# Softmax probabilities scaled by their reciprocal row sums on GpSimd, ahead of the transposes, instead of scaling the attention output on VectorE

## The chip, the cores and the metric

The kernel runs on one core of a Trainium2 chip. The metric is the device time of one execution in microseconds (us). The core has five engines with queues of their own, which meet only at semaphores: TensorE (PE in the rows; PEld is its weight load), VectorE (DVE), ScalarE (ACT), GpSimd (POOL) and SyncE (SP), which issues the DMAs.

## What is computed

A pre-norm transformer block on x of shape (4, 2048, 512) in float32: attention with 16 heads of 32 columns and a window of 128 keys to either side, then a linear layer with ternary weights and inputs rounded to integers.

```python
x = x + attention(layernorm(x))
x = x + ffn(layernorm(x))

# attention, per head
scores = einsum(q, k) * dh ** -0.5 + where(|i - j| <= 128, 0, -inf)
attn = softmax(scores)
out = einsum(attn, v); out = out @ wo.T + bo

# ffn
q_weight = sign(w) * (|w| > 0.5 * mean|w|)
i_scale = max|x| / 127
out = clip(round(x / i_scale), -128, 127) @ q_weight.T * mean|w| * i_scale + bias
```

## The kernel before

The 8192 rows are 64 blocks of 128, four blocks to a chunk, 16 chunks. The first stage (some 60 us) loads and splits the weights; the attention stage runs chunk by chunk; the last stage (from about 1640 us) does the ternary layer. The change lies in the attention stage.

A chunk has 16 slots (`SLOTS`). Slot s handles block q = s // 4 and group g = s % 4 of four heads (`HG = 4`). The four heads of slot n go through this chain:

- TensorE `score` (L951): the scores of each head against up to three key blocks, 384 columns, in a PSUM bank.
- VectorE `maximum` (L738): adds the mask, writes `probs`, takes the row maximum.
- ScalarE (L557): exponential of `probs` in place, with the row sum in `row_sum`.
- VectorE `invert` (L728): the reciprocals, `inv_sum`.
- In the next slot TensorE `turn` (L964): transposes the probabilities of each head, three 128x128 blocks, into one of two banks; ScalarE (`copy_even`, L543) and VectorE (`copy_odd`, L724) copy them to `probs_t`.
- TensorE `attend` (L981) at the end of that slot: probabilities times v, four heads side by side, in `o_bank`.
- VectorE `normalise` (L745): output times reciprocals, into `att`.

The output lies transposed, with head and column on the partitions and rows on the free axis, so the reciprocals have to lie so too. For that GpSimd's `repeat` (L455) copies `inv_sum` 32 times for each head into `spread`, TensorE transposes `spread` behind head 3 (L968), and the last `copy_odd` takes the 128 extra columns with it to `probs_t`.

TensorE's queue in a slot is written out by hand: transposes of heads 0 and 1 of the slot before; in slots 2 to 5 the four transposes of an X unit (L897); the scores of this slot; transposes of heads 2 and 3 and of `spread`; one unit of projection work (Q, K, V, or O, twelve products of 512 columns, L886 to L888); `attend` of the slot before. `PLAN` says which unit a slot has:

```python
PLAN = {0: ["Q2"], 1: ["Q3"], 2: ["X0", "O"], 3: ["X1", "V0"], 4: ["X2", "V1"], 5: ["X3", "K0"], 6: ["O"],
        7: ["K1"], 8: ["K2"], 9: ["K3"], 10: ["O"], 11: ["V2"], 12: ["V3"], 13: ["Q0"], 14: ["O"], 15: ["Q1"]}
```

The unit's PSUM bank is drained by ScalarE for Q and K and by VectorE for V (`finish`, L642) and O (`finish_out`, L674). VectorE's queue in a slot: `invert` and `copy_odd` of head 1 for the slot before, the drain of an X unit (L633), maxima of heads 0 and 1, `copy_odd` of head 3, maxima of heads 2 and 3, statistics (`x1_stats`, L683 to L687, in the slot behind an O; `block_stats`, L615 and L618, in slots 8 to 11; `norm`, L622, in slots 12 to 15), the drain of V or O, `normalise`.

GpSimd's queue: `repeat` once a slot; `residual` (L429) in slots 0, 4, 8 and 12; `low` (L447), which makes the low part of the attention output for the O unit and waits for ScalarE's high part, in slots 1, 5, 9 and 13; `rstd` (L400, L402) in slot 12, `x1_power` in slot 3.

Of the kernel before, what the change touches and what calls it, by code (L numbers as in the profile page):

```python
# [17 lines left out]
F32 = mybir.dt.float32  # L18
F32R = mybir.dt.float32r
BF16 = mybir.dt.bfloat16  # L20
ALU = mybir.AluOpType
# [3 lines left out]
P = 128  # L25
BATCH, SEQ, D = 4, 2048, 512
HEADS = 16
DH = D // HEADS
# [3 lines left out]
GROUPS = D // P  # L32
HG = P // DH
ROWS = BATCH * SEQ
BLOCKS = ROWS // P
# [3 lines left out]
SLOTS = CB * GROUPS  # L39
RING = 2 * CB  # L40
WIN = 3 * P
# [43 lines left out]
def preln_block_kernel(nc, x, wq, bq, wk, bk, wv, bv, wo, bo, wf, bf, out):  # L85
# [5 lines left out]
    with ctx:  # L91
        def sb(name, shape, dt):
            return ctx.enter_context(nc.sbuf_tensor(name, shape, dt))

        def sem(name):
            return ctx.enter_context(nc.semaphore(name))
# [17 lines left out]
        probs = sb("probs", [P, 2 * HG, WIN], F32)  # L114

        PT_W = HG * WIN + P
# [11 lines left out]
        ident = sb("ident", [P, P], F32)  # L128
        ident_b = sb("ident_b", [P, P], BF16)
        mask = sb("mask", [P, WIN], BF16)  # L130
        neg_max = sb("neg_max", [P, 2 * HG], F32)
        row_sum = sb("row_sum", [P, 2 * HG], F32)
        inv_sum = sb("inv_sum", [P, 2, HG], F32)
        spread = sb("spread", [P, 2, HG, DH], F32)
        bn = sb("bn", [P, 2, 6], F32)
        bn_x1 = sb("bn_x1", [P, 2, 6], F32)
        ln_stat = sb("ln_stat", [P, CB, 2], F32)
# [38 lines left out]
        max_done = sem("max_done")  # L176
        exp_done = sem("exp_done")
        inv_done = sem("inv_done")
        spread_done = sem("spread_done")
        turned = sem("turned")  # L180
        out_even = sem("out_even")
        out_odd = sem("out_odd")
# [28 lines left out]
        def count(value):  # L211

            return max(value, 0) if isinstance(value, int) else value

        def hold(eng):


            eng.sem_inc(held)
# [28 lines left out]
        def seen(phase, s):  # L247


            q = s // GROUPS  # L250
            if s < 0:
                phase, q = (phase - 1) % SEQ_CHUNKS, CB - 1
            return (1 if phase == 0 and q == 0 else 0), (2 if phase == SEQ_CHUNKS - 1 and q == CB - 1 else 3)
# [134 lines left out]
        def _(pool):  # L388
# [58 lines left out]
                nc.gpsimd.tensor_tensor(att_lo[:, :, :], att[:, parity, :, :], att_hi[:, :, :].bitcast(F32),  # L447
                                        ALU.subtract).then_inc(att_low, 1)

            def repeat(n, parity):  # L450

                pool.wait_ge(inv_done, n + 1)
                pool.wait_ge(turned, count((n - 1) * HG))
                hold(pool)
                nc.gpsimd.tensor_copy(spread[:, parity, :, :], inv_sum[:, parity, :].unsqueeze(2).to_broadcast([P, HG, DH])  # L455
                                      ).then_inc(spread_done, 1)

            def step(c, half, first, last, phase):
                us = units(c, first, last)
                for s in range(SLOTS):  # L460
                    q = s // GROUPS
                    if s == 12 and not (isinstance(c, int) and c + 2 >= CHUNKS):
                        rstd(c + 2)


                    if not (first and s == 0):
                        repeat(c * SLOTS + s - 1, (s - 1) % 2)
                    if s % GROUPS == 1 and not (first and q == 0):
                        b = c * CB - 1 + q
                        low(b, (q + 1) % 2, previous_out(c, first, last, q))  # L470
                    if s % GROUPS == 0:
                        if not (first and q == 0):
                            residual(c * CB - 1 + q, (q + 1) % 2)
                    if s == 3 and not first:
                        x1_power(c - 1, *((1, CB - 1) if isinstance(c, int) and c == 1 else (0, CB)))
                    if last and s == 7:

                        pool.wait_ge(w_sums, 1)
                        nc.gpsimd.partition_all_reduce(small[:, 1:2], small[:, 0:1], P,
                                                       bass.bass_isa.ReduceOp.add).then_inc(w_sums, 1)  # L480

            steps(pool, step)
            repeat(BLOCKS * GROUPS - 1, 1)
            residual(BLOCKS - 1, 1)
            low(BLOCKS - 1, 1, previous_out(CHUNKS, False, True, 0))

# [124 lines left out]
        def _(dve):  # L611
# [105 lines left out]
            def copy_odd(n, parity, h, keys):  # L717
                dve.wait_ge(turned, n * HG + h + 1)
                if h == 1:
                    dve.wait_ge(pv_done, count(n - 1))  # L720
                lo, hi = keys[0] * P, keys[1] * P
                if h == HG - 1:
                    hi = WIN + P
                nc.vector.tensor_copy(probs_t[:, parity, h * WIN + lo:h * WIN + hi], t_bank[1][:, lo:hi]).then_inc(out_odd, 1)  # L724

            def invert(n, parity):
                dve.wait_ge(exp_done, (n + 1) * HG)
                nc.vector.reciprocal(inv_sum[:, parity, :],  # L728
                                     row_sum[:, parity * HG:(parity + 1) * HG]).then_inc(inv_done, 1)

            def maximum(n, parity, h, keys):
                j = parity * HG + h
# [8 lines left out]

            def normalise(n, parity, g, block_parity):
                dve.wait_ge(pv_done, n + 1)
                dve.wait_ge(out_odd, (n + 1) * 2)
                nc.vector.tensor_tensor(att[:, block_parity, g, :], o_bank[:, g * P:(g + 1) * P],  # L745
                                        probs_t[:, parity, HG * WIN:PT_W], ALU.mult).then_inc(att_done, 1)

            def step(c, half, first, last, phase):
                us = units(c, first, last)
                for s in range(SLOTS):  # L750
# [1 line left out]
                    has_previous = not (first and s == 0)  # L752
                    keys, keys_before = seen(phase, s), seen(phase, s - 1)
                    if has_previous:
                        invert(n - 1, 1 - parity)
                        copy_odd(n - 1, 1 - parity, 1, keys_before)
                    for t, kind, i, u, hi_no in us:
                        if t == s and kind == "X":
# [23 lines left out]
                    for t, kind, i, u, hi_no in us:  # L782
                        if t == s and kind == "O":
                            finish_out(q, half, c * CB - 1 + q, u)
                        elif t == s and kind in "VW":
                            finish(kind, i, u, hi_no, 1 - half, c + 1)
                    if has_previous:
                        normalise(n - 1, 1 - parity, (s - 1) % GROUPS, ((s - 1) // GROUPS) % 2)

# [4 lines left out]

            steps(dve, step)
            last_slot = BLOCKS * GROUPS - 1
            copy_odd(last_slot, 1, 1, END)
            invert(last_slot, 1)
            copy_odd(last_slot, 1, 3, END)
            normalise(last_slot, 1, GROUPS - 1, 1)  # L800
            last_unit = UNIT0 + (CHUNKS - 1) * len(FULL) + len(step_units(False, True))
# [65 lines left out]
        def _(pe):  # L867
# [87 lines left out]

            def turn(n, parity, h, keys):

                pe.wait_ge(exp_done, n * HG + h + 1)
                if h % 2 == 0:
                    pe.wait_ge(out_even, n * 2 + h // 2)  # L960
                else:
                    pe.wait_ge(out_odd, n * 2 + h // 2)
                for j in range(*keys):
                    last = nc.tensor.transpose(t_bank[h % 2][:, j * P:(j + 1) * P],  # L964
                                               probs[:, parity * HG + h, j * P:(j + 1) * P], ident[:, :])
                if h == HG - 1:
                    pe.wait_ge(spread_done, n + 1)
                    last = nc.tensor.transpose(t_bank[1][:, WIN:WIN + P],  # L968
                                               spread[:, parity, :, :].rearrange("p h d -> p (h d)"), ident[:, :])
                last.then_inc(turned, 1)  # L970

            def attend(n, parity, q, g, half, keys):
# [104 lines left out]
```

## Time and profile before

| | us |
|---|---|
| median of three runs | 1804.55 |
| lowest and highest | 1802.77, 1805.08 |
| the profiled execution | 1804.29 |
| its span in the trace | 1802.5 |
| busy in the span: PE, DVE, ACT, POOL | 1699, 1328, 1115, 355 |

An engine that is busy 94% of the span, as TensorE is, has little time in which it waits. The attention stage takes about 1575 us of the span; a slot takes about 6.1 us. Start times and durations in the rows are microseconds from the span's start unless marked ns; what an engine's idle time ended with stands in brackets behind "<-".

### The profile page before, as it was taken

To read this page: it belongs to the slowest core of one execution; us is meant where nothing else is said; L and a number is where in the kernel's file an instruction comes from. 1 tells how busy PE (TensorE), PEld (TensorE's weight loads), DVE (VectorE), ACT (ScalarE), POOL (GpSimd) and SP (SyncE) were. 2 spreads that over 40 slices of the span, in tenths; PEclk is the share of its full clock that TensorE was granted. 3 is DMA by queue.
4 is the path that set the end of the run, shared out by engine and by line. 5 is a ranking of instruction groups with operands and counts; after the bars stand their busy time and mean duration, and the time that the engine had idled before them with its cause. 6 is when DMAs were issued, how large, how long until landed. Compare 5 with 4: busy or idle time off the path is not lost.

```text
span 1802.5 us, 47831 instructions
## 1 busy us (share of the span) xinstructions
PE 1699.2 (94%) x15312; PEld 1216.5 (67%) x15312; DVE 1328.3 (74%) x3964; ACT 1114.8 (62%) x2955; POOL 354.9 (20%) x498
## 2 busy tenths in 40 slices
PE   7999999999999999999999999999999999974666
PEld 6677777777777777777777777777777777652222
DVE  5677777777676767777777767777777766775998
ACT  2566666666666656666666666666666666652655
POOL 1011111111111111211111111112111111113554
PEclk9999999999999999999999999999999999997987
DMA  4000101010101001010101000010101010012765
GB/s 164 25 25 30 42 25 42 21 48 25 48 25 44 18 27 48 20 42 25 49 25 48 25 33 31 25 49 25 37 25 48 25 48 13 25 48 76 234 231 198
DMA packets 48659, 93.00 MB, mean 52 GB/s; under 512 B 4512, under 2 KB 4512, under 8 KB 48416
## 3 DMA queue, kind: packets, MB, share of 16 engines
q1 hardware_dynamic: 48416, 89.93, 14.9%
q8 instruction: 131, 2.15, 0.5%
q14 instruction: 112, 0.92, 0.2%
HBM read 56.37 MB, written 33.55 MB: 50 GB/s over the span
## 4 chain that ended last, share of the span: by engine, by line
PE 86%; DVE 7%; issue 5%; ACT 1%; DMA 0%; POOL 0%; DVEq 0%; SPq 0%; POOLq 0%; ACTq 0%
PE bank L964 21%; PE bank L886 13%; PE bank L888 13%; PE bank L887 13%; PE bank L951 11%; PE bank L981 11%; DVE probs_t L833 2%; DVE probs_t L838 2%; PE bank L968 2%; PE bank L897 1%; PE bank L1033 1%; DVE probs L738 1%; DMA probs<-in_L_attn_wk_dram 0%; DVE xt_lo L633 0%; DVE v L843 0%
## 5 line engine op out<-in xcount | busy, mean ns | idle before, releaser
L557 ACT ACTIVATE probs<-probs,neg_max 128x384 f32<-128x384 f32 (+1 forms) x1024 | 609.2, 597 | 69.7 <-DVE neg_max L738 65.9
L738 DVE CUSTOM_DVE_ANT_0 probs<-bank,mask 128x384 f32<-128x384 f32 (+1 forms) x1024 | 510.1, 535 | 81.7 <-PE bank L951 81.1
L543 ACT COPY probs_t<-bank 128x384 f32<-128x384 f32 (+1 forms) x512 | 238.2, 465 | 477.8 <-PE bank L964 477.2
L964 PE MATMUL bank<-ident,probs 128*128 128x128 f32 x2944 | 439.0, 284 | 12.1 <-issue 7.0
L964 PEld LDWEIGHTS bank<-ident,probs 128*128 128x128 f32 x2944 | 315.2, 142 | 189.4 <-issue 119.6
L724 DVE COPY probs_t<-bank 128x384 f32<-128x384 f32 (+2 forms) x512 | 311.1, 608 | 75.2 <-PE bank L964 65.5
L455 POOL COPY spread<-inv_sum 128x128 f32<-128x128 f32 x256 | 74.6, 291 | 922.2 <-DVE inv_sum L728 606.7
L951 PE MATMUL bank<-keys_t,queries_t 32*128 32x384 f32 (+2 forms) x2304 | 232.9, 483 | 0.8 <-DVE v L642 0.8
L981 PE MATMUL bank<-probs_t,v 128*32 128x128 f32 x5888 | 215.3, 278 | 9.3 <-issue 5.2
L981 PEld LDWEIGHTS bank<-probs_t,v 128*32 128x32 f32 x5888 | 146.4, 110 | 97.8 <-issue 91.8
L557 ACT ACTIVATION_READ_ACCUMULATOR probs<-probs,neg_max 128x1 f32 x1024 | 192.4, 188 | 0.0
L745 DVE TENSOR_TENSOR att<-bank,probs_t 128x128 f32<-128x128 f32 x256 | 74.1, 290 | 148.8 <-PE bank L981 145.0
L447 POOL TENSOR_TENSOR att_lo<-att,att_hi 128x512 fp32r<-128x512 f32 x64 | 81.5, 1273 | 312.5 <-ACT att_hi L564 312.5
L951 PEld LDWEIGHTS bank<-keys_t,queries_t 32*128 32x128 f32 x2304 | 91.7, 184 | 43.9 <-issue 42.7
L886 PE MATMUL bank<-wo_hi,att_hi 128*128 128x512 f32 x256 | 106.4, 415 | 2.7 <-POOL att_lo L447 2.5
L886 PE MATMUL bank<-xt_hi,wq_hi 128*128 128x512 f32 x256 | 106.2, 415 | 0.0
L886 PE MATMUL bank<-wv_hi,xt_hi 128*128 128x512 f32 x256 | 105.9, 414 | 0.2
L886 PE MATMUL bank<-xt_hi,wk_hi 128*128 128x512 f32 x256 | 105.3, 411 | 0.5 <-DVE xt_lo L633 0.5
L888 PE MATMUL bank<-wo_hi,att_lo 128*128 128x512 f32 x256 | 100.8, 394 | 0.0
L887 PE MATMUL bank<-wo_lo,att_hi 128*128 128x512 f32 x256 | 100.8, 394 | 0.0
L888 PE MATMUL bank<-xt_hi,wq_lo 128*128 128x512 f32 x256 | 100.6, 393 | 0.0
L888 PE MATMUL bank<-xt_hi,wk_lo 128*128 128x512 f32 x256 | 100.4, 392 | 0.0
(103 smaller groups left out, 2437.6 us busy)
## 6 DMA issues: line engine op xcount, KB each, us to landing
x_in<-in_L_attn_x_dram SPq DMA_DIRECT2D x16, 1024.0 KB, 5.4
x_res<-in_L_attn_x_dram SPq DMA_DIRECT2D x64, 256.0 KB, 2.6
out_dram<-x_res SPq DMA_DIRECT2D x64, 256.0 KB, 2.1
out_dram<-v SPq DMA_DIRECT2D x32, 512.0 KB, 3.0
x_in<-out_dram SPq DMA_DIRECT2D x16, 512.0 KB, 3.8
probs<-out_dram SPq DMA_DIRECT2D x16, 512.0 KB, 3.7
probs<-in_L_attn_wk_dram SPq DMA_DIRECT2D x1, 1024.0 KB, 8.3
probs_t<-in_L_attn_wv_dram SPq DMA_DIRECT2D x1, 1024.0 KB, 10.8
```

Source lines behind the costliest of these rows:

```text
L447: nc.gpsimd.tensor_tensor(att_lo[:, :, :], att[:, parity, :, :], att_hi[:, :, :].bitcast(F32), ALU.subtract).then_inc(att_low, 1)
L455: nc.gpsimd.tensor_copy(spread[:, parity, :, :], inv_sum[:, parity, :].unsqueeze(2).to_broadcast([P, HG, DH])).then_inc(spread_done, 1)
L543: nc.scalar.copy(probs_t[:, parity, h * WIN + keys[0] * P:h * WIN + keys[1] * P], t_bank[0][:, keys[0] * P:keys[1] * P]).then_inc(out_even, 1)
L557: nc.scalar.activation(probs[:, j, cols], probs[:, j, cols], ACT.Exp, bias=neg_max[:, j:j + 1], scale=-1.0, accum_out=row_sum[:, j:j + 1]) ...
L724: nc.vector.tensor_copy(probs_t[:, parity, h * WIN + lo:h * WIN + hi], t_bank[1][:, lo:hi]).then_inc(out_odd, 1)
L738: nc.vector.tensor_tensor_reduce(out=probs[:, j, cols], in0=scores[h][:, cols], in1=mask[:, cols], scale=-SCALE, scalar=FAR, op0=ALU.add, ...
L886: nc.tensor.matmul(dst, stat_hi(t), mov_hi(t), start=(t == 0), stop=False)
L887: nc.tensor.matmul(dst, stat_hi(t), mov_lo(t), start=False, stop=False)
L888: last = nc.tensor.matmul(dst, stat_lo(t), mov_hi(t), start=False, stop=(t == KT - 1))
L951: last = nc.tensor.matmul(scores[h][:, at:at + hi - lo], queries_t[part, g, rows_q], keys_t[part, g, lo:hi], start=(j == 0), stop=(j == le ...
L964: last = nc.tensor.transpose(t_bank[h % 2][:, j * P:(j + 1) * P], probs[:, parity * HG + h, j * P:(j + 1) * P], ident[:, :])
L981: last = nc.tensor.matmul(o_bank[h * DH:(h + 1) * DH, g * P:(g + 1) * P], v[:, k, col:col + DH], probs_t[:, parity, h * WIN + j * P:h * WI ...
```

## The change

Each head's probabilities are multiplied by the reciprocal of their row sum while the rows still lie on the partitions. A new function `divide` on GpSimd does this in place, one tensor_scalar of 128x384 for each head, and TensorE's `turn` now waits for it (`shared_out`) instead of for the exponential. The copy to `spread`, its transpose, and the extra columns of the copy to `probs_t` go; `normalise` becomes a plain copy. The reciprocals are made in two pairs of heads: pair 0 at the end of the slot itself, behind the drain of the unit, pair 1 at the start of the next slot. In GpSimd's queue `divide` of a slot stands at the end of that slot's work, where `repeat` stood at the beginning of the next.

```diff
-            def repeat(n, parity):
-
-                pool.wait_ge(inv_done, n + 1)
-                pool.wait_ge(turned, count((n - 1) * HG))
-                hold(pool)
-                nc.gpsimd.tensor_copy(spread[:, parity, :, :], inv_sum[:, parity, :].unsqueeze(2).to_broadcast([P, HG, DH])
-                                      ).then_inc(spread_done, 1)
+            def divide(n, parity, keys):
+
+                for h in range(HG):
+                    j = parity * HG + h
+                    cols = slice(keys[0] * P, keys[1] * P)
+                    if h % 2 == 0:
+                        pool.wait_ge(inv_done, n * 2 + h // 2 + 1)
+                        if not isinstance(n, int):
+                            hold(pool)
+                    nc.gpsimd.tensor_scalar(probs[:, j, cols], probs[:, j, cols], inv_sum[:, j:j + 1], None,
+                                            ALU.mult).then_inc(shared_out, 1)
...
-                    if not (first and s == 0):
-                        repeat(c * SLOTS + s - 1, (s - 1) % 2)
...
+                    divide(c * SLOTS + s, s % 2, seen(phase, s))
...
-                if h == HG - 1:
-                    hi = WIN + P
...
-            def invert(n, parity):
-                dve.wait_ge(exp_done, (n + 1) * HG)
-                nc.vector.reciprocal(inv_sum[:, parity, :],
-                                     row_sum[:, parity * HG:(parity + 1) * HG]).then_inc(inv_done, 1)
+            def invert(n, parity, pair):
+                j = parity * HG + pair * 2
+                dve.wait_ge(exp_done, n * HG + pair * 2 + 2)
+                nc.vector.reciprocal(inv_sum[:, j:j + 2], row_sum[:, j:j + 2]).then_inc(inv_done, 1)
...
-                dve.wait_ge(out_odd, (n + 1) * 2)
-                nc.vector.tensor_tensor(att[:, block_parity, g, :], o_bank[:, g * P:(g + 1) * P],
-                                        probs_t[:, parity, HG * WIN:PT_W], ALU.mult).then_inc(att_done, 1)
+                nc.vector.tensor_copy(att[:, block_parity, g, :], o_bank[:, g * P:(g + 1) * P]).then_inc(att_done, 1)
...
-                        invert(n - 1, 1 - parity)
+                        invert(n - 1, 1 - parity, 1)
...
+                    invert(n, parity, 0)
                     if has_previous:
                         normalise(n - 1, 1 - parity, (s - 1) % GROUPS, ((s - 1) // GROUPS) % 2)
...
-                pe.wait_ge(exp_done, n * HG + h + 1)
+                pe.wait_ge(shared_out, n * HG + h + 1)
...
-                if h == HG - 1:
-                    pe.wait_ge(spread_done, n + 1)
-                    last = nc.tensor.transpose(t_bank[1][:, WIN:WIN + P],
-                                               spread[:, parity, :, :].rearrange("p h d -> p (h d)"), ident[:, :])
```

GpSimd's queue in the loop over chunks, from `low` of slot 9 on, before:

```order
108 L447 TENSOR_TENSOR att_lo<-att,att_hi 128x512 [waits unit_done]
109 L452 REGISTER_ALU
110 L453 REGISTER_ALU [waits inv_done]
111 L455 COPY spread<-inv_sum 128x128 [waits turned]
```

And with the change:

```order
242 L446 TENSOR_TENSOR att_lo<-att,att_hi 128x512 [waits unit_done]
243 L455 ISA
244 L458 TENSOR_SCALAR probs<-probs,inv_sum 128x384 [waits inv_done]
245 L458 TENSOR_SCALAR probs<-probs,inv_sum 128x384
246 L455 REGISTER_ALU
247 L458 TENSOR_SCALAR probs<-probs,inv_sum 128x384 [waits inv_done]
248 L458 TENSOR_SCALAR probs<-probs,inv_sum 128x384
```

The four divides of the slot stand directly behind `low`; the lone copy has gone.

VectorE's queue at the end of slot 10 and the start of slot 11 (`finish_out`, `normalise`, `invert`, `copy_odd`), before:

```order
734 L674 ISA x_res,x_stat<-bank,x_res 128x512 [waits res_ready]
735 L674 ISA x_stat 128x1
736 L744 REGISTER_ALU [waits pv_done]
737 L745 TENSOR_TENSOR att<-bank,probs_t 128x128 [waits out_odd]
738 L727 ISA
739 L728 RECIPROCAL inv_sum<-row_sum 128x4 [waits exp_done]
740 L724 COPY probs_t<-bank 128x384 [waits pv_done,turned]
```

And with the change:

```order
755 L675 ISA x_res,x_stat<-bank,x_res 128x512 [waits res_ready]
756 L675 ISA x_stat 128x1
757 L728 RECIPROCAL inv_sum<-row_sum 128x2 [waits exp_done]
758 L743 COPY att<-bank 128x128 [waits pv_done]
759 L728 RECIPROCAL inv_sum<-row_sum 128x2 [waits exp_done]
760 L723 COPY probs_t<-bank 128x384 [waits pv_done,turned]
```

One reciprocal has moved up to between the drain of the unit and `normalise`; the other stays where the single one was.

## Rows read from the trace of the kernel before

**Rows 1.** The page: busy us, share, count; and the chain's share by engine.

```profile
PE 1699.2 (94%) x15312; PEld 1216.5 (67%) x15312; DVE 1328.3 (74%) x3964; ACT 1114.8 (62%) x2955; POOL 354.9 (20%) x498
...
PE 86%; DVE 7%; issue 5%; ACT 1%; DMA 0%; POOL 0%; DVEq 0%; SPq 0%; POOLq 0%; ACTq 0%
```

**Rows 2.** The chain in order of time: start us, us, what; one chunk apart.

```profile
852.42 0.57 PE bank L981 x16
...
950.86 0.79 PE bank L981 x24
```

**Rows 3.** Timeline, all engines, slot 10: start us, us, engine, line, operation.

```profile
902.13 1.28 POOL L447 TENSOR_TENSOR att_lo<-att,att_hi 128x512 fp32r<-128x512 f32 x1 [4.92 <-ACT att_hi L564]
...
902.19 0.88 PE L964 MATMUL bank<-ident,probs 128*128 128x128 f32 x6
...
903.00 0.93 PE L951 MATMUL bank<-keys_t,queries_t 32*128 32x384 f32 x8
...
903.35 0.30 POOL L455 COPY spread<-inv_sum 128x128 f32<-128x128 f32 x1
...
904.57 0.27 PE L968 MATMUL bank<-ident,spread 128*128 128x128 f32 x1
...
907.81 0.69 DVE L674 CUSTOM_DVE_ANT_0 x_res<-bank,x_res 128x512 f32<-128x512 f32 x1 [0.15 <-PE bank L888]
...
908.31 0.88 PE L964 MATMUL bank<-ident,probs 128*128 128x128 f32 x6
...
908.54 0.29 DVE L745 TENSOR_TENSOR att<-bank,probs_t 128x128 f32<-128x128 f32 x1
908.75 0.17 DVE L728 RECIPROCAL inv_sum<-row_sum 128x4 f32<-128x4 f32 x1
...
909.16 0.29 POOL L455 COPY spread<-inv_sum 128x128 f32<-128x128 f32 x1 [5.52 <-DVE inv_sum L728]
```

**Rows 4.** Groups on GpSimd by shape: busy us, mean ns of one.

```profile
L400 POOL TENSOR_SCALAR ln_stat<-ln_stat 128x4 f32<-128x4 f32 x16 | 3.7, 231 | 110.3 <-DVE ln_stat L618 110.3
...
L416 POOL MEMSET mask<- 128x384 bf16 x1 | 0.4, 417 | 0.0
...
L405 POOL MEMSET ident<- 128x128 f32 x1 | 0.2, 204 | 0.3 <-POOLq L1066 0.3
```

**Rows 5.** Timelines of GpSimd and of TensorE at the attention stage's end.

```profile
1633.15 1.26 POOL L447 TENSOR_TENSOR att_lo<-att,att_hi 128x512 fp32r<-128x512 f32 x1 [2.06 <-ACT att_hi L564]
...
1634.55 0.76 PE L886 MATMUL bank<-wo_hi,att_hi 128*128 128x512 f32 x1 [2.47 <-POOL att_lo L447]
```

**Rows 6.** Timelines of TensorE and VectorE in slots 7, 11, 15 and 2.

```profile
883.83 0.88 PE L964 MATMUL bank<-ident,probs 128*128 128x128 f32 x6
...
888.28 0.69 DVE L683 BATCH_NORM_STATS2 bn_x<-x_res 128x6 f32<-128x512 f32 x1
...
915.32 0.69 DVE L642 TENSOR_TENSOR v<-bank,bias_v 128x512 f32<-128x512 f32 x1 [0.29 <-issue]
...
937.67 0.69 DVE L683 BATCH_NORM_STATS2 bn_x<-x_res 128x6 f32<-128x512 f32 x1
...
938.95 0.51 DVE L622 TENSOR_SCALAR x_in<-x_in,ln_stat,ln_rstd 128x512 f32<-128x512 f32 x1
...
951.58 0.87 PE L964 MATMUL bank<-ident,probs 128*128 128x128 f32 x6
...
957.66 0.69 DVE L674 CUSTOM_DVE_ANT_0 x_res<-bank,x_res 128x512 f32<-128x512 f32 x1 [0.92 <-PE bank L888]
```

**Rows 7.** Timelines of GpSimd and VectorE in the last stage.

```profile
1701.18 2.69 POOL L494 TENSOR_TENSOR v<-x_in,bias_f 128x1024 f32<-128x1024 f32 x1 [1.72 <-DMA out_dram<-v]
...
1702.24 1.91 DVE L838 TENSOR_SCALAR probs_t<-probs_t 128x512 f32<-128x512 f32 x1
```

**Rows 8.** Stretches: length; busy us by engine; then granted clock, DMA share, GB/s.

```profile
1560.00:1580.00 20.00, 16.89 (x192) 11.38 (x192) 17.46 (x55) 13.73 (x41) 3.61 (x6) 1.00 0.06 16
1580.00:1600.00 20.00, 14.63 (x142) 9.88 (x143) 13.41 (x46) 10.79 (x32) 3.62 (x6) 0.83 0.05 14
```

More of the change, by code:

```diff
@@ L130, in preln_block_kernel @@
         mask = sb("mask", [P, WIN], BF16)
+        inv_sum = sb("inv_sum", [P, 2 * HG], F32)
         neg_max = sb("neg_max", [P, 2 * HG], F32)
         row_sum = sb("row_sum", [P, 2 * HG], F32)
-        inv_sum = sb("inv_sum", [P, 2, HG], F32)
-        spread = sb("spread", [P, 2, HG, DH], F32)
         bn = sb("bn", [P, 2, 6], F32)
@@ L178, in preln_block_kernel @@
         inv_done = sem("inv_done")
-        spread_done = sem("spread_done")
+        shared_out = sem("shared_out")
         turned = sem("turned")
@@ L480, in step @@
                                                        bass.bass_isa.ReduceOp.add).then_inc(w_sums, 1)
+                    divide(c * SLOTS + s, s % 2, seen(phase, s))
             steps(pool, step)
-            repeat(BLOCKS * GROUPS - 1, 1)
             residual(BLOCKS - 1, 1)
@@ L796, in _ @@
             last_slot = BLOCKS * GROUPS - 1
+            invert(last_slot, 1, 1)
             copy_odd(last_slot, 1, 1, END)
-            invert(last_slot, 1)
             copy_odd(last_slot, 1, 3, END)
```

## The prediction

> **What bounds the kernel now.** I read the busy line of the page first: TensorE is busy 1699 of 1802.5 us, GpSimd 355 of them; the chain that ended last lies on TensorE for 86% of the span and on GpSimd for none of it [rows 1]. Then the chain in order of time: attend at the end of slot 1 comes at 852.42 us and again, one chunk of 16 slots later, at 950.86 [rows 2]. So a chunk takes 98.44 us, a slot 6.15 us, and 16 chunks 1575 us of the span. The reader is to see that the other engines' times count only where TensorE would wait for them, and that the change puts a new engine between the exponentials and TensorE's transposes.
>
> The timeline of all engines around slot 10 is the view on which the rest stands [rows 3]. The first six transposes start at 902.19, the scores at 903.00: 0.81 us for six, 0.135 us each. Call A the start of head 1's transposes, 0.405 us behind that of head 0: 902.60 here. From A to the next A one slot passes.
>
> **What is removed.** 256 transposes of `spread` (the L968 row in [rows 3] is one) at 0.135 us on the bound engine: 34.6 us, 2.16 us a chunk. This is the only gain on the path. The `spread` copies of GpSimd leave (0.29 us each) on an engine with idle time, the fourth `copy_odd` is 128 columns shorter on VectorE, and `normalise` becomes a copy; all lie beside TensorE's work. The extra reciprocal per slot on VectorE (one of four columns becomes two of two) costs a tenth of a microsecond there, covered likewise. If nothing else happened, the kernel would take 1804.3 - 34.6 = 1770 us. A slot that does not wait would take 6.12 - 0.135 = 5.99 us.
>
> **What is added: duration.** 1024 `divide` instructions on GpSimd, four a slot. No tensor_scalar of this width is in the trace. From below: the memset of 128x384 takes 0.417 us, which reads nothing and writes half the bytes [rows 4]. From above: the subtraction with two tensor inputs takes 1.28 us at 512 columns [rows 3], so three quarters, 0.96 us, at 384. Nearest is an instruction with one tensor input: the four-column tensor_scalar costs 0.231 us, and two memsets (0.204 at 128 columns, 0.417 at 384) grow by 0.83 ns a column [rows 4], giving 0.231 + 380 x 0.00083 = 0.55 us. The 128-column copy at 0.29 us [rows 3] lies near the same line. I take d = 0.55, and 0.417 and 0.96 for the range.
>
> The Trainium skill, GPSIMD Engine Reference, section 3.1, puts a body of at most two operations at about 1.03 cycles an element and otherwise the best loop at 1.8, at 1.2 GHz; for 384 columns the second is 0.58 us of work, and with the 0.231 us above an estimate of d = 0.81 and, by the sum below, some 2290 us. No run here shows which one holds for this instruction.
>
> **What is added: the wait.** TensorE takes the transposes of heads 0 and 1 of the previous slot first, before the scores. Both now need `invert(pair 0)` on VectorE and then two divides one behind the other. `invert` stands at the end of VectorE's slot, behind the drain of the projection unit, and that drain waits for TensorE's last product. In slot 10 `finish_out` starts at 907.81, 5.21 us behind A, or 5.08 without the removed transpose; the instruction behind it starts 0.73 later, and GpSimd starts 0.41 after a reciprocal (908.75 to 909.16) [rows 3]. From A to the first divide: 5.08 + 0.73 + 0.41 = 6.22 us, already later than the 5.99 at which TensorE wants to start head 1. Then 2d, and from GpSimd to TensorE 0.1 us (0.14 in [rows 5]). The slot becomes 6.22 + 1.1 + 0.1 = 7.4 us. The wait lands ahead of the scores, so maxima, exponentials and the next drain all move with it: nothing takes it back. Heads 2 and 3 follow while TensorE does head 1 and the scores (1.27 us), so they add nothing at d = 0.55.
>
> The same working for each slot of a chunk, A to first divide:
> Slots 6, 10, 12, 14 (a drain, nothing in front): 6.22 each, 24.9.
> Slots 2 and 4 have the X transposes too: the drain starts at 957.66, 5.68 behind A (951.58 + 0.405) [rows 6]; less 0.135, plus 0.73 + 0.41: 6.68 each, 13.4. Slot 3 has `x1_stats` ahead of its drain as well: 6.9.
> Slot 11 has `x1_stats` and `block_stats` in front: the drain starts at 915.32 [rows 6], 6.60 behind A (908.31 + 0.405) [rows 3]: 7.6.
> Slots 1, 5, 9 and 13 have no VectorE drain, but `low` (L447) stands ahead of `divide` in GpSimd's queue. In slot 9 it starts at 902.13 [rows 3], 5.65 behind A (one slot of 6.12 before 902.60), and holds the queue 1.22 us (902.13 to 903.35), so 5.65 - 0.135 + 1.22 = 6.74; for 1, 9 and 13, 20.2. Slot 5 has the X transposes too, which put slot 2's drain 0.46 later than slot 10's: 7.2.
> Slot 7: the maxima end at 888.28, 4.05 behind A (883.83 + 0.405), less 0.135, then `x1_stats` 1.28 us (937.67 to 938.95) [rows 6] and 0.41: 5.6. Slot 15 has a `norm` of 0.51 too: 6.1.
> These 14 slots make 91.9 us, and with 1.2 us each for two divides and the handover 108.7. Slot 8, with the shorter `block_stats` in place of `x1_stats`, I put between 5.99 and slot 7's 6.8: 6.4. Slot 0 has nothing in front: 3.91 + 0.41 + 1.2 = 5.5, under 5.99, so hidden. Sum: 108.7 + 6.4 + 6.0 = 121.1 us a chunk, against 98.4: 22.7 more, 363 us over 16 chunks. The 32 slots at the ends of sequences have heads two blocks wide, with divides 0.1 us shorter: 6 us back. The profiled execution took 1804.3 us, which is the median of the runs (1804.55) to 0.3 us. 1804.3 + 357 = 2161; **forecast 2160 us**.
>
> With d = 0.417 the same sum is 117.1 us a chunk, 2096 us. With d = 0.96 it is 120.2 + 7.2 + 6.3, and head 3 waits 0.25 us in some twelve slots: 136.7 a chunk, 2411 us.
>
> **A cost weighed and left out.** In the last stage a VectorE tensor_scalar of 512 columns started at 1702.24 and took 1.91 us, ending together with the GpSimd instruction that ran from 1701.18 for 2.69 us [rows 7]; it was held. `norm` is of that kind. In slots 13 to 15 it starts 3.9 us or more behind A, while GpSimd is idle (its four divides are done 1 us behind A); in slot 12 GpSimd's `rstd` and `residual` end just before, at about 3.7. It also has 1 us until the drain. I count nothing; 1.3 us once a chunk, 20 us, if slot 12 is caught. The Trainium skill, GPSIMD Engine Reference, section 8 (Key points), says that GpSimd contends with VectorE instructions in a two-port mode or with two SBUF inputs. By that rule the maxima and the drains, which read one tensor from PSUM, are spared; the held row agrees with its first half, and the second half would leave the sum as it is.
>
> **The rivals.**
> One: GpSimd runs the divide near its two-input pace, d = 0.7 to 0.96: 2230 to 2411 us by the same sum. For it: tensor_tensor is its common use here at 2.5 ns a column. Against: one tensor input. 18%.
> Two: TensorE's granted clock falls in the new gaps. From 1560 to 1580 us it was busy 84% at clock 1.00, from 1580 to 1600 73% at 0.83 [rows 8]. Afterwards it would be busy about 96 of 121 us, 79%, between the two. At a mean clock of 0.93, its 96 us of work a chunk cost 7 more: 2160 + 115 = 2275 us. 14%.
> Three: no slower than before. The wait vanishes if the divides fit into the time between the inversion and head 1. It decides at A to first divide + 2d + 0.1 = 5.99, which means the first divide at 4.8 us behind A; only slot 0 has that. For it to hold everywhere, the exponentials would have to be inverted ahead of the drain in VectorE's queue, and the order of the change puts them behind: 1770 us. 2%.
> Four: the loss is there but part of it is taken back, because waits that TensorE now has in slots 11 and 12 vanish or a drain starts earlier than in the rows: half the loss, 1985 us. 4%.
>
> **How the numbers follow.** The forecast has 62%, the rivals 18, 14, 2 and 4. The range from 2080 to 2400 takes in the forecast with d from below, the clock rival and most of rival one; it leaves out rivals three and four and the slowest end of one. A measurement of this kernel can tell about 0.2% from no change. Slower by more than that: all cases but rival three, 97%; within it 1%; faster 2%.
>
> **What would show it.** The divides in the group list: count 1024, mean 0.55 us, GpSimd busy about 355 - 75 (256 `spread` copies) + 560 = 840 us. Idle TensorE ahead of the transposes of head 0 and 1, released by GpSimd, about 1 us or more in most slots and near none in slot 0. Slot periods of 7.4 us at slot 10, near 8 behind `low`, and the longest behind slot 11. The chain of waits should have shares of GpSimd and VectorE that it lacks now, above all the drain, the reciprocal and the divide in turn. A granted clock of 1.00 in the middle; if it is under 0.95 there, rival two. A chunk of 99 us or less would make the whole reading wrong; divides of 0.9 us, only their size.

## The result and the profile after

The changed kernel takes 2722.8 us (median of four runs, 2719.6 to 2726.3) against 1803.7 us before: a ratio of 1.510, 95% interval 1.507 to 1.513. The forecast was 2160 us with a range of 2080 to 2400. The direction and the place of the loss were as forecast; its size was 919 us where 356 were expected, and the time lies outside the range.

The page of the changed kernel, its busy line, the granted clock in 40 slices and the chain that ended last, against [rows 1]:

```profile
PE 2034.5 (75%) x15055; PEld 1350.0 (50%) x15056; DVE 1334.5 (49%) x4220; ACT 1108.9 (41%) x2955; POOL 1496.3 (55%) x1266
...
PEclk9888888898889988888889998988888888876698
...
PE 43%; POOL 25%; issue 15%; DVE 14%; ACT 2%; DVEq 1%; POOLq 1%; DMA 0%; ACTq 0%; SPq 0%
```

GpSimd, on 0% of the chain before, now holds 25% of it and VectorE 14%, where it had 7%. VectorE and ScalarE do as much work as before. TensorE has the 256 transposes of `spread` fewer (one record more is missing from the count) and yet 335 us more busy time: its clock is granted at 0.8 to 0.9 of full speed in most slices.

The groups on GpSimd by shape, busy us and mean ns, against [rows 4]:

```profile
L458 POOL TENSOR_SCALAR probs<-probs,inv_sum 128x384 f32<-128x384 f32 x896 | 1098.2, 1243 | 725.7 <-DVE inv_sum L728 718.8 <-issue 6.8
L458 POOL TENSOR_SCALAR probs<-probs,inv_sum 128x256 f32<-128x256 f32 x128 | 116.1, 924 | 112.6 <-DVE inv_sum L728 112.6
```

One divide takes 1.24 us where the forecast had 0.55 and, at the top of its range, 0.96. The two widths give 2.5 ns a column and 0.29 us besides.

TensorE's transposes wait for the divides for 595 us in all. The row gives engine and line waiting, what for, us in total, times, the longest:

```profile
PE bank L962 <- POOL probs L458: 595.0, 592, 11.0
```

The timeline of slot 10 in a later chunk, which answers [rows 3]:

```profile
2005.82 4.90 POOL L458 TENSOR_SCALAR probs<-probs,inv_sum 128x384 f32<-128x384 f32 x4
2007.12 0.55 PE L962 MATMUL bank<-ident,probs 128*128 128x128 f32 x3 [2.08 <-POOL probs L458]
2008.34 0.55 PE L962 MATMUL bank<-ident,probs 128*128 128x128 f32 x3 [0.68 <-POOL probs L458]
2008.82 0.93 PE L949 MATMUL bank<-keys_t,queries_t 32*128 32x384 f32 x8
...
2009.67 0.55 PE L962 MATMUL bank<-ident,probs 128*128 128x128 f32 x3
2010.78 0.55 PE L962 MATMUL bank<-ident,probs 128*128 128x128 f32 x3 [0.56 <-POOL probs L458]
...
2014.30 0.69 DVE L675 CUSTOM_DVE_ANT_0 x_res<-bank,x_res 128x512 f32<-128x512 f32 x1 [0.49 <-PE bank L886]
...
2014.92 0.16 DVE L728 RECIPROCAL inv_sum<-row_sum 128x2 f32<-128x2 f32 x1
...
2015.28 4.90 POOL L458 TENSOR_SCALAR probs<-probs,inv_sum 128x384 f32<-128x384 f32 x4 [4.56 <-DVE inv_sum L728]
...
2017.80 0.55 PE L962 MATMUL bank<-ident,probs 128*128 128x128 f32 x3 [0.67 <-POOL probs L458]
```

Read it from A, the start of head 1's transposes at 2008.34, to the next A at 2017.80: 9.46 us, where 7.4 were forecast for this slot. The chain is the forecast's: TensorE's unit, the drain at 2014.30, the reciprocal, GpSimd 0.36 us later, two divides in 2.45 us, TensorE 0.07 us behind them. The one link that the forecast had only in its slow case is the wait at 2010.78. The four divides take 4.90 us in a row, and head 3's transposes start 1.11 us behind head 2's where 0.41 is usual; the profile counts 0.56 us of the 0.70 as idle. So the unit and its drain move too (the drain to 5.96 us behind A instead of 5.08), and the next divide starts 6.94 us behind A instead of 6.22. The clock was 1.00 in this slot.

### The profile page after: what moved, and what is told of

It is laid out like the page before. It is cut to its first block, busy times and chain, and to the rows that moved or that the text cites. A ratio compares the mean times of both kernels' runs of the same rounds, so it can differ in the third digit from the quotient of the medians.

```text
span 2717.8 us, 47849 instructions
## 1 busy us (share of the span) xinstructions
PE 2034.5 (75%) x15055; PEld 1350.0 (50%) x15056; DVE 1334.5 (49%) x4220; ACT 1108.9 (41%) x2955; POOL 1496.3 (55%) x1266
## 4 chain that ended last, share of the span: by engine, by line
PE 43%; POOL 25%; issue 15%; DVE 14%; ACT 2%; DVEq 1%; POOLq 1%; DMA 0%; ACTq 0%; SPq 0%
POOL probs L458 24%; PE bank L962 13%; PE bank L949 7%; PE bank L884 7%; PE bank L885 6%; PE bank L886 6%; DVE probs L737 3%; PE bank L975 2%; DVE probs_t L836 2%; DVE probs_t L831 2%; DVE x_res L675 1%; PE bank L895 1%; DVE v L643 1%; ACT probs L558 1%; DVE inv_sum L728 1%
## 5 line engine op out<-in xcount | busy, mean ns | idle before, releaser
L458 POOL TENSOR_SCALAR probs<-probs,inv_sum 128x384 f32<-128x384 f32 (+1 forms) x1024 | 1214.3, 1203 | 838.3 <-DVE inv_sum L728 831.4
L962 PE MATMUL bank<-ident,probs 128*128 128x128 f32 x2944 | 629.8, 339 | 596.8 <-POOL probs L458 595.0
L962 PEld LDWEIGHTS bank<-ident,probs 128*128 128x128 f32 x2944 | 377.3, 166 | 946.0 <-POOL probs L458 783.2
L723 DVE COPY probs_t<-bank 128x384 f32<-128x384 f32 (+1 forms) x512 | 276.9, 541 | 786.1 <-PE bank L962 785.2
L949 PE MATMUL bank<-keys_t,queries_t 32*128 32x384 f32 (+2 forms) x2304 | 311.7, 629 | 0.8 <-DVE v L643 0.8
L743 DVE COPY att<-bank 128x128 f32<-128x128 f32 x256 | 72.7, 284 | 190.2 <-PE bank L975 188.3
L949 PEld LDWEIGHTS bank<-keys_t,queries_t 32*128 32x128 f32 x2304 | 113.3, 229 | 57.5 <-issue 55.7
L884 PE MATMUL bank<-wo_hi,att_hi 128*128 128x512 f32 x256 | 122.3, 478 | 2.6 <-POOL att_lo L446 2.5
L885 PE MATMUL bank<-wv_lo,xt_hi 128*128 128x512 f32 x256 | 108.2, 423 | 0.0
L885 PE MATMUL bank<-xt_lo,wq_hi 128*128 128x512 f32 x256 | 106.2, 415 | 0.0
```

The source lines that it names most:

```text
L458: nc.gpsimd.tensor_scalar(probs[:, j, cols], probs[:, j, cols], inv_sum[:, j:j + 1], None, ALU.mult).then_inc(shared_out, 1)
L884: nc.tensor.matmul(dst, stat_hi(t), mov_hi(t), start=(t == 0), stop=False)
L885: nc.tensor.matmul(dst, stat_hi(t), mov_lo(t), start=False, stop=False)
L949: last = nc.tensor.matmul(scores[h][:, at:at + hi - lo], queries_t[part, g, rows_q], keys_t[part, g, lo:hi], start=(j == 0), stop=(j == le ...
```

## The experiments

What is open: is it the duration of the divide, what in it, the queue places, or the clock; and can the idea pay at all. A time given without a ratio is that of a single execution; the four of the changed kernel lie within 7 us.

### The removed work alone

```diff
-                    divide(c * SLOTS + s, s % 2, seen(phase, s))
...
-                pe.wait_ge(shared_out, n * HG + h + 1)
+                pe.wait_ge(exp_done, n * HG + h + 1)
```

> The changed kernel without any divide; the transposes wait for the exponential as before (no division). This is the removed work alone. By the forecast: 34.6 us less than before, 1769 us. Rival, the removed transposes were partly hidden by waits of TensorE for the copies of its banks: 1780 to 1800 us.

Measured: 1773.9 us, ratio 0.982 (0.981 to 0.984), 31.7 us less than the 1805.6 of the kernel before, measured beside it. The removed transposes are worth what the forecast said (34.6 us), nearly in full.

### What in the divide is slow

```diff
-                    nc.gpsimd.tensor_scalar(probs[:, j, cols], probs[:, j, cols], inv_sum[:, j:j + 1], None,
+                    nc.gpsimd.tensor_scalar(probs[:, j, cols], probs[:, j, cols], 1.0, None,
```

> The changed kernel with the divide's scalar a constant 1.0 in the instruction in place of the column of reciprocals (so the probabilities stay undivided). The changed kernel's divide took 1.24 us at 384 columns and 0.92 at 256. If GpSimd's tensor_scalar has that price whatever its second operand is: 1.24 us again, and about 2720 us. Rival, the operand read per partition makes it slow: 0.5 to 0.6 us for one, and by the forecast's own sum about 2160 to 2180 us.

Measured: 2685.9 us, 37 us less than the changed kernel. Groups on GpSimd, busy us and mean ns:

```profile
L458 POOL TENSOR_SCALAR probs<-probs 128x384 f32<-128x384 f32 x896 | 1024.9, 1169 | 770.4 <-DVE inv_sum L728 762.7 <-issue 7.2
L458 POOL TENSOR_SCALAR probs<-probs 128x256 f32<-128x256 f32 x128 | 105.6, 849 | 116.5 <-DVE inv_sum L728 116.5
```

The operand read per partition costs 0.07 us a divide and nothing per column: (1169 - 849) / 128 is again 2.5 ns. The rival falls.

```diff
-                    nc.gpsimd.tensor_scalar(probs[:, j, cols], probs[:, j, cols], inv_sum[:, j:j + 1], None,
-                                            ALU.mult).then_inc(shared_out, 1)
+                    nc.gpsimd.tensor_copy(probs[:, j, cols], probs[:, j, cols]).then_inc(shared_out, 1)
```

> The changed kernel with a tensor_copy of the same 384 columns onto themselves in place of the divide (no division). If the price belongs to tensor_scalar: the copy takes about 0.5 us (0.29 at 128 columns before, and 0.83 ns for each further column), and the kernel about 2150 us. Rival, everything that GpSimd reads and writes back at this width or in place costs 2.5 ns a column, or the other engines' traffic slows it: 1.2 us and about 2700 us.

Measured: 2132.1 us. The same group, and the one at 256 columns:

```profile
L458 POOL COPY probs<-probs 128x384 f32<-128x384 f32 x896 | 416.7, 507 | 825.8 <-DVE inv_sum L727 825.7
...
L458 POOL COPY probs<-probs 128x256 f32<-128x256 f32 x128 | 46.0, 400 | 125.9 <-DVE inv_sum L727 125.9
```

0.84 ns a column, the slope that the forecast took from the memsets. So neither reading and writing in place at this width, nor what the other engines do meanwhile, is slow by itself: the price belongs to tensor_scalar. What in tensor_scalar costs it is not shown; a tensor_scalar that writes elsewhere than it reads was not run. With d = 0.507 in the forecast's sum a chunk takes 91.9 + 14 x 1.11 + 6.3 + 6.0 = 119.7 us, and the kernel 1804 + 16 x 21.3 - 6 = 2139 us; 2132 were measured.

This close agreement is in part luck, as one chunk of this run shows slot by slot. The rows are slots 9, 10, 14, 15, 0 and 6, from one start of head 0's transposes to the next: length; busy us of PE, PEld, DVE, ACT, POOL; then the granted clock:

```profile
1061.80:1069.62 7.82, 6.22 (x56) 4.32 (x57) 4.58 (x17) 4.56 (x12) 3.12 (x6) 1.00 0.01 3
1069.62:1076.76 7.14, 6.21 (x56) 4.31 (x56) 4.84 (x17) 3.47 (x10) 1.85 (x5) 1.00 0.00 0
...
1101.09:1109.85 8.76, 7.83 (x56) 5.29 (x57) 4.61 (x16) 3.47 (x10) 1.85 (x5) 0.81 0.00 0
1109.85:1116.96 7.11, 6.22 (x57) 4.32 (x57) 5.57 (x18) 4.16 (x11) 1.94 (x5) 1.00 0.23 76
1116.96:1123.03 6.07, 6.07 (x57) 4.31 (x57) 3.10 (x11) 4.16 (x11) 3.39 (x6) 1.00 0.00 0
...
1162.03:1170.74 8.71, 7.78 (x56) 5.54 (x57) 4.15 (x15) 3.47 (x10) 1.85 (x5) 0.80 0.00 1
```

By the forecast's list with d = 0.507 these slots take 7.85, 7.33, 7.33, 7.2, 6.0 and 7.33 us. Where the clock was 1.00 the list holds; in 13 such slots of this chunk it is 1.8 us too long in all. In the other three (12, 14 and 6) the clock was 0.8, and they took 3.9 us more than the list. The two misses nearly cancel.

```diff
-                    nc.gpsimd.tensor_scalar(probs[:, j, cols], probs[:, j, cols], inv_sum[:, j:j + 1], None,
-                                            ALU.mult).then_inc(shared_out, 1)
+                    nc.gpsimd.tensor_tensor(probs[:, j, cols], probs[:, j, cols],
+                                            inv_sum[:, j:j + 1].to_broadcast([P, (keys[1] - keys[0]) * P]),
+                                            ALU.mult).then_inc(shared_out, 1)
```

> The changed kernel with the divide written as a tensor_tensor of GpSimd whose second input is the reciprocal repeated along the columns. The kernel's other tensor_tensor took 1.27 us at 512 columns, so 0.96 at 384, less than tensor_scalar's 1.24: by the forecast's sum 2411 us, and up to 40 more for the clock, 2400 to 2460. Rival, repeating one element costs what the pointer operand costs: 1.24 us and about 2720.

Measured: 2339.0 us, 384 us less than the changed kernel for the same arithmetic:

```profile
L458 POOL TENSOR_TENSOR probs<-probs,inv_sum 128x384 f32<-128x384 f32 x896 | 713.7, 828 | 760.7 <-DVE inv_sum L729 753.4 <-issue 7.2
```

0.83 us each, below the expected 0.96. The forecast's sum with four in 3.18 us (2d = 1.59) is 91.9 + 14 x 1.69 + 6.9 + 6.0 = 128.5 us a chunk, 2280 us; the clock was 0.92 instead of 0.98 in this run, and 59 us stay on top of the sum.

```diff
-                    cols = slice(keys[0] * P, keys[1] * P)
+                    cols = slice(keys[0] * P, keys[0] * P + P)
```

> The changed kernel with each divide cut to its first 128 columns (the rest of the probabilities stays undivided). From the changed kernel's two widths (1.243 us at 384, 0.924 at 256) a line: 0.29 us and 2.5 ns a column, so 0.61 us. If the loss is the duration of two divides in front of TensorE, the forecast's own sum with d = 0.61 gives 2170 to 2190 us. Rival, waiting for GpSimd has a price of its own that does not shrink with the width: 2400 us or more.

Measured: 2247.8 us with 0.603 us a divide. The duration is as the line says; the time is 60 to 80 us above the expectation, on a clock of 0.93. It is nearer to the first theory than to the rival's 2400. The sum has no term for the clock.

### The clock

```diff
-                pe.wait_ge(shared_out, n * HG + h + 1)
                 if h % 2 == 0:
                     pe.wait_ge(out_even, n * 2 + h // 2)
                 else:
                     pe.wait_ge(out_odd, n * 2 + h // 2)
+                if h < 2:
+                    for i in range(8 if h == 0 else 5):
+                        nc.tensor.transpose(t_bank[h][:, 0:P], ident[:, :], ident[:, :])
+                pe.wait_ge(shared_out, n * HG + h + 1)
```

> The changed kernel with idle work on TensorE where it waits for GpSimd: eight transposes of the identity ahead of head 0's wait, five ahead of head 1's, into the bank that the head's own transposes then overwrite. The changed kernel had a mean granted clock of 0.87. If the gaps lower the clock and the clock costs the 80 us that the sum with d = 1.24 leaves open (2640 against 2723): clock above 0.95 and 2630 to 2670 us. Rival, the 80 us are waits that the sum lacks: 2720 us or more, whatever the clock.

Measured: 2590.9 us with a clock of 0.979: 132 us less than the changed kernel, by 3328 transposes more. One stretch of 200 us in each, busy us of PE, PEld, DVE, ACT, POOL, then the granted clock. The changed kernel:

```profile
1000.00:1200.00 200.00, 155.66 (x1139) 105.26 (x1137) 91.89 (x306) 81.29 (x221) 111.49 (x94) 0.85 0.08 25
```

With the filler:

```profile
1000.00:1200.00 200.00, 172.56 (x1499) 123.76 (x1497) 98.96 (x335) 84.92 (x231) 121.33 (x102) 0.99 0.06 20
```

So the gaps cost the clock, and with the clock back the time was 132 us shorter, more than the 80 that the sum had left open. This is a net figure: TensorE's own work, without the 464 us of filler, took some 320 us less (2176 - 464 = 1712 us busy, against 2034), and most of that TensorE spent waiting for the chain through GpSimd. Where it falls, it falls to half. The changed kernel's timeline around 1321 us, with its stretches of 4 us:

```profile
1318.21 0.44 PE L962 MATMUL bank<-ident,probs 128*128 128x128 f32 x2 [1.60 <-POOL probs L458]
1319.11 0.44 PE L962 MATMUL bank<-ident,probs 128*128 128x128 f32 x2 [0.46 <-POOL probs L458]
...
1322.43 0.63 PE L886 MATMUL bank<-wv_hi,xt_lo 128*128 128x512 f32 x1
...
1324.46 0.39 PE L886 MATMUL bank<-wv_hi,xt_lo 128*128 128x512 f32 x1
```

```profile
1320.00:1324.00 4.00, 4.00 (x19) 3.03 (x19) 3.37 (x13) 3.01 (x10) 2.06 (x3) 0.57 0.00 0
1324.00:1328.00 4.00, 2.54 (x25) 1.52 (x23) 1.34 (x6) 0.00 (x1) 1.46 (x2) 1.00 0.01 2
```

A mean of 0.57 in the first stretch is the 1.2 GHz level for most of it and 2.4 GHz for the rest. It comes behind two waits of 1.60 and 0.46 us, while TensorE is itself working without a gap: products start 0.43 us apart there and 0.23 us apart behind it.

### The places in the queues

```diff
                     maximum(n, parity, 3, keys)
+                    invert(n, parity, 0)
...
-                    invert(n, parity, 0)
                     if has_previous:
```

> The changed kernel with the first reciprocal of a slot moved ahead of the statistics and of the drain of V or O in VectorE's queue, right behind the last maximum. If that place in the queue costs what the forecast says, the eight slots with a V or O drain start their divides 1.1 to 3.2 us sooner, some 14 us a chunk: about 2480 to 2540 us. Rival, the divides themselves and the low part of the attention output ahead of them set the pace: no more than 60 us less, 2660 us or above.

Measured: 2347.0 us, 376 us less than the changed kernel, with divides as slow as there (1.25 us) and a clock of 0.91. The place of the reciprocal behind the drain costs more than I expected: I had counted the eight slots with a drain, but in slots 7, 8 and 15 the statistics stood in front as well. By the forecast's list that is 1.3, 0.9 and 1.8 us a chunk more, or 64 us over 16 chunks. The clock rose from 0.87 to 0.91 besides; this run doesn't separate its part.

```diff
+                    if not (first and s == 0):
+                        divide(c * SLOTS + s - 1, (s - 1) % 2, seen(phase, s - 1), (2, 3))
                     if s == 12 and not (isinstance(c, int) and c + 2 >= CHUNKS):
                         rstd(c + 2)
...
+                    divide(c * SLOTS + s, s % 2, seen(phase, s), (0, 1))
                     if s % GROUPS == 1 and not (first and q == 0):
                         b = c * CB - 1 + q
                         low(b, (q + 1) % 2, previous_out(c, first, last, q))
-                    divide(c * SLOTS + s, s % 2, seen(phase, s))
```

(with the tensor_tensor and the early reciprocal of above)

> All divides still on GpSimd, but as tensor_tensor (0.83 us each at 384 columns); the first reciprocals right behind the last maximum; and in GpSimd's queue heads 2 and 3 of the slot before first, heads 0 and 1 ahead of the low part. By the forecast's sum the first divide starts 4.3 us behind A, two take 1.6, the handover 0.1: 6.0 us, where an unhindered slot has 5.99. In the four slots with the low part heads 2 and 3 come some 0.9 us late. 1774 us without divides plus about 60 to 100: 1830 to 1880 us. Rival, feeding TensorE through GpSimd costs more than the durations say: above 1950.

Measured: 1914.3 us, ratio 1.062 (1.059 to 1.065), clock 0.98. From 2723 to 1914 us with all 1024 products still on GpSimd: 88% of the loss lay in the instruction chosen, in two places in queues, and in the clock that followed. It is some 34 us above the expectation's upper end. Three lines of GpSimd's timeline show where it still waits:

```profile
1029.40 1.61 POOL L458 TENSOR_TENSOR probs<-probs,inv_sum 128x384 f32<-128x384 f32 x2 [3.17 <-DVE inv_sum L732]
1030.97 1.27 POOL L446 TENSOR_TENSOR att_lo<-att,att_hi 128x512 fp32r<-128x512 f32 x1
1032.20 1.61 POOL L458 TENSOR_TENSOR probs<-probs,inv_sum 128x384 f32<-128x384 f32 x2
```

The low part now stands ahead of heads 2 and 3, and TensorE waits for head 2 behind it, as expected for four slots in sixteen. But head 3 comes late in other slots too. TensorE's transposes of heads 2 and 3 in the slot above, and in one without the low part:

```profile
1033.16 0.54 PE L966 MATMUL bank<-ident,probs 128*128 128x128 f32 x3 [0.69 <-POOL probs L458]
1033.87 0.55 PE L966 MATMUL bank<-ident,probs 128*128 128x128 f32 x3 [0.17 <-POOL probs L458]
...
1256.13 0.55 PE L966 MATMUL bank<-ident,probs 128*128 128x128 f32 x3
1256.84 0.55 PE L966 MATMUL bank<-ident,probs 128*128 128x128 f32 x3 [0.17 <-POOL probs L458]
```

Head 3's start 0.71 us behind head 2's, where 0.41 is usual: the second pair's divides wait for the second reciprocals at the start of the slot. In slots 3 to 5 the X transposes in between hide this. If some twelve others lose 0.3 us each, that is an estimate of 58 us over the kernel, which the expectation lacked.

### Other engines

```diff
+            def share(n, parity, pair, keys):
+                cols = slice(keys[0] * P, keys[1] * P)
+                dve.wait_ge(inv_done, n * 2 + pair + 1)
+                if not isinstance(n, int):
+                    hold(dve)
+                for j in range(parity * HG + pair * 2, parity * HG + pair * 2 + 2):
+                    nc.vector.tensor_scalar(probs[:, j, cols], probs[:, j, cols], inv_sum[:, j:j + 1], None,
+                                            ALU.mult).then_inc(shared_out, 1)
...
                     maximum(n, parity, 3, keys)
+                    invert(n, parity, 0)
+                    share(n, parity, 0, keys)
...
                         invert(n - 1, 1 - parity, 1)
+                        share(n - 1, 1 - parity, 1, keys_before)
```

> The divides on VectorE in place of GpSimd: heads 0 and 1 with their reciprocals right behind the last maximum, heads 2 and 3 behind the second reciprocals at the start of the next slot. Some 0.33 us each (0.54 us at 512 columns with two pointers before). They fit into VectorE's idle time in most slots; slots 3, 11 and 15, where statistics fill it, get up to 1.3 us later. 1773 us without any divide plus 10 to 40: 1780 to 1815 us, so from 1.4% faster than before to no change. Rival, VectorE becomes the bound in every slot or is held by GpSimd's low part and residual: 1850 us or more.

Measured: 1896.2 us, ratio 1.051 (1.048 to 1.054). VectorE was busy 1388 of the 1540 us from 60 to 1600 us, against 1122 before: the rival's case. It is not the bound alone, as TensorE was busy 1462 of them and has 60% of the chain, VectorE 24%. A product of 384 columns took 0.46 us on average where 0.33 was expected, in part because GpSimd held it. VectorE's and GpSimd's timelines of this kernel:

```profile
1021.87 0.75 DVE L735 TENSOR_SCALAR probs<-probs,inv_sum 128x384 f32<-128x384 f32 x2
...
1023.71 1.30 DVE L735 TENSOR_SCALAR probs<-probs,inv_sum 128x384 f32<-128x384 f32 x2
```

```profile
1023.19 1.27 POOL L446 TENSOR_TENSOR att_lo<-att,att_hi 128x512 fp32r<-128x512 f32 x1 [15.46 <-ACT att_hi L564]
```

Two products take 0.75 us alone and 1.30 while GpSimd's subtraction runs to 1024.46, as in [rows 7].

```diff
+                nc.vector.tensor_scalar(probs[:, j, cols], probs[:, j, cols], inv_sum[:, j:j + 1], None,
+                                        ALU.mult).then_inc(shared_out[0], 1)
...
+                act.wait_ge(inv_done, n * 2 + 2)
+                nc.scalar.activation(probs[:, j, cols], probs[:, j, cols], ACT.Copy,
+                                     scale=inv_sum[:, j:j + 1]).then_inc(shared_out[2], 1)
...
-                        divide(c * SLOTS + s - 1, (s - 1) % 2, seen(phase, s - 1), (2, 3))
+                        divide(c * SLOTS + s - 1, (s - 1) % 2, seen(phase, s - 1), (3,))
...
-                    divide(c * SLOTS + s, s % 2, seen(phase, s), (0, 1))
+                    divide(c * SLOTS + s, s % 2, seen(phase, s), (1,))
```

> The four divides of a slot shared out: head 0 on VectorE and head 1 on GpSimd right behind the first reciprocals, head 2 on ScalarE (0.6 us) and head 3 on GpSimd (tensor_tensor, 0.83 us) behind the second ones, which now stand ahead of the copy of the attention output. No engine gets more than 1.7 us a slot and none of the four stands behind another in the way of head 1 but by 0.1 us. 1774 us without divides plus 5 to 35: 1780 to 1810 us, so up to 1.4% faster than before. Rival, the statistics slots of VectorE and ScalarE's extra work ahead of its first copy take the gain: 1820 us or more.

Measured: 1881.2 us, ratio 1.042 (1.039 to 1.044). The best of the versions that divide, and still slower than before. TensorE waits for GpSimd only once, 11 us; what it waits for most in the transposes is ScalarE's copy of `probs_t` (57 us). The version also made a collision of its own. The groups of the divides on VectorE and GpSimd, and one pair of them:

```profile
L748 DVE TENSOR_SCALAR probs<-probs,inv_sum 128x384 f32<-128x384 f32 x224 | 237.4, 1060 | 28.3 <-DVE inv_sum L740 9.7
L457 POOL TENSOR_TENSOR probs<-probs,inv_sum 128x384 f32<-128x384 f32 x448 | 370.3, 827 | 905.0 <-DVE inv_sum L740 896.3 <-issue 7.7
```

```profile
1023.87 1.07 DVE L748 TENSOR_SCALAR probs<-probs,inv_sum 128x384 f32<-128x384 f32 x1 [0.15 <-DVE inv_sum L740]
1023.90 0.83 POOL L457 TENSOR_TENSOR probs<-probs,inv_sum 128x384 f32<-128x384 f32 x1 [3.37 <-DVE inv_sum L740]
```

Both wait for the same reciprocals and start together. VectorE's product takes 1.06 us on average, where it took 0.37 with GpSimd idle, and the statistics and the second reciprocals behind it come as much later. How much of the loss this is was not tested. No version run here with the probabilities divided ahead of the transposes beat the kernel before.

## Why the prediction was wrong

**The removed work.** 34.6 us was forecast, 31.7 measured. Right.

**The duration of the divide.** This is the step that failed: "Nearest is an instruction with one tensor input", 0.231 + 380 x 0.00083 = 0.55 us, with 0.96 as the bound from above. The runs show 1.24 us. The slope of 0.83 ns a column holds for GpSimd's copy (0.84) and memset, not for its tensor_scalar, which takes 2.5 ns a column with a constant as with a pointer operand. Even the bound failed, since a tensor_scalar with one tensor input is slower than a tensor_tensor with a repeated second input (0.83 us). The only tensor_scalar in the trace had four columns and could say nothing of the slope. The Trainium skill, GPSIMD Engine Reference, section 3.1, has 1.03 cycles an element for bodies of up to two operations, 0.86 ns at 1.2 GHz, and about 1.8 cycles, 1.5 ns, as the best case beyond. The copy's 0.84 ns agrees with the first; tensor_scalar's 2.5 ns is 3.0 cycles, slower than both, and there the measurement decides.

**The wait and the sum.** The chain was right, and so was its list of slots where the clock was full: within 0.6 us for each of 13 slots of the copy run. That the whole sum came to 2139 against 2132 us there was in part luck, as it has no term for the clock. With d = 1.225 (four divides in 4.90 us) it is 91.9 + 14 x 2.55 = 127.6, slots 8 and 0 at 7.8 and 6.9, and some 9 us of waits for head 3: 151 us a chunk, about 2640 us. With the clock held up, 2591 were measured; the changed kernel has 2723. "Heads 2 and 3 add nothing" was tied to d = 0.55 and fell with it.

**The queue places.** Slot 10 came as forecast but for the two terms above, the divide's duration and head 3's wait. The reciprocal's place behind the drain was rightly named as a cause; that moving it would give 376 us was not in the expectation of that run.

**The clock.** Rival two, with 14%, had its mechanism right: 0.87 was granted on average, and holding it up gave 132 us back. It came on top of the divide's price and not in place of it; the forecast had treated the rivals as alternatives, while a longer gap makes both worse at once. That is the second reason why 2400 was too low an upper end.

**The rivals.** Rival one, the slow divide, was what happened, at a rate beyond its own end of 0.96 us. Rival three, no loss, was as far off as stated: the version nearest to it, with the first divide 4.3 us behind A in most slots, still loses 6%, because heads 2 and 3 then come late.

In sum, of 919 us: 32 were gained by the removed work; the chain with a divide of 0.51 us cost 358 (1774 to 2132); the slower divide and the wait for head 3 459 (2132 to 2591); the clock 132 (2591 to 2723). The terms are not pure. The copy run had a clock of 0.95, and TensorE was busy 1767 us in it against 1670 without divides, for the same instructions; so part of the 358 belongs to the clock, and the 459 would be larger by about as much.

## What to carry to other kernels

Before work goes to an engine in front of the bound one, find in a trace that very operation at two widths; a kindred instruction of the same engine, even one that does more, is no bound. Then ask what stands ahead of the new step in each in-order queue: here two places in queues and the form of the instruction made the difference between 51% and 6% slower. And if the new wait opens gaps on TensorE, price its clock on top of the gaps. When a step is split between VectorE and GpSimd, look whether the two halves run at the same moment.

## What the runs showed of the hardware

GpSimd at 384 float32 columns: copy 0.51 us, tensor_tensor with a repeated second input 0.83, tensor_scalar with a constant 1.17, with a pointer operand 1.24. The order is not what the number of inputs suggests.

VectorE's tensor_scalar of 384 float32 columns took 0.37 us with GpSimd idle and 1.06 us on average beside a GpSimd tensor_tensor that started with it; GpSimd's own took 0.83 us either way.

Useless work made the kernel faster: 3328 transposes of the identity in TensorE's gaps took 132 us, or 5%, off it, by keeping the granted clock at 0.98 instead of 0.87.
